# Query weights first on one DMA queue, small inputs on another, constant exponential and warm-ups at the start

## The diff under test

The DMA issues of the context, x and the mask move from SyncE to ScalarE, so the query weights are SyncE's first. ScalarE issues context, x and base, waits for a constant made by VectorE, takes its exponential into a tile that nothing reads, and issues the mask. In ORDER, the gate tanh (c.tanh), the picks copy (c.picks), the identity cast (g.ident), the mask steps and the eviction of v0 (c.v0) stand later. The warm-up matmuls are 18 ahead of cT instead of 17, 5 ahead of k0 instead of 2, and 6 ahead of a1, which had none.

```diff
 ORDER = """
-d.cstats d.cstats d.cstats c.picks g.ctx d.ctx A0.stats:0 c.tanh cT A0.stats:0 c.cT A0.stats:0 d.masks A0.rstd:0
-A0.stats:1 k0 d.masks A0.norm:0 v0 A0.stats:1 d.masks c.k0 A0.stats:1 d.masks A0.xT:0 A0.rstd:1 a1 A0.cxT:0 g.ident
-A0.norm:1 c.v0 a2 c.a1 a0 c.a2 a3 c.a0 A0.gate:0 c.a3 A0.xT:1 A0.s0:0 A0.cxT:1 A0.s1:0 A0.m0:0 A0.s2:0 A0.e0:0
+d.cstats d.cstats d.cstats g.ctx d.ctx A0.stats:0 cT A0.stats:0 c.cT A0.stats:0 A0.rstd:0
+A0.stats:1 k0 A0.norm:0 v0 A0.stats:1 c.k0 c.tanh A0.stats:1 A0.rstd:1 a1 A0.xT:0 A0.cxT:0 d.masks c.a1 c.picks a2 d.masks
+A0.norm:1 d.masks g.ident a0 c.a2 d.masks a3 c.v0 c.a0 A0.gate:0 c.a3 A0.xT:1 A0.s0:0 A0.cxT:1 A0.s1:0 A0.m0:0 A0.s2:0 A0.e0:0
...
 WARM = """
-cT=17 k0=2 w3sim=5 F1.xT:0=7 F1.out:0=3 F1.hT:1=10 F2.combT:1=9 F2.o0:1=4 A3.pb:0=6 F3.downT:0=9 F3.downT:1=8
+cT=18 k0=5 a1=6 w3sim=5 F1.xT:0=7 F1.out:0=3 F1.hT:1=10 F2.combT:1=9 F2.o0:1=4 A3.pb:0=6 F3.downT:0=9 F3.downT:1=8
...
+        first_exp = sb("first_exp", [P, 1])
...
         def _(sp):
             full, free, drained, wait = helpers(sp)
-            sp.dma_start(ctx[:, :], ctx_in).then_inc(s_c_loaded, 16)
-            sp.dma_start(x[:, :, :], x_in.rearrange("(t p) d -> p t d", p=P)).then_inc(s_x_loaded, 16)
-            sp.dma_start(mask_st[:, :], mask_in).then_inc(s_m_loaded, 16)
             for pack in list(PACKS)[1:]:
...
+            act.dma_start(ctx[:, :], ctx_in).then_inc(s_c_loaded, 16)
+            act.dma_start(x[:, :, :], x_in.rearrange("(t p) d -> p t d", p=P)).then_inc(s_x_loaded, 16)
             act.dma_start(W["pack_base"], packs["base"]).then_inc(loaded["base"], 16)
+            act.wait_ge(s_ones, 1)
+            act.activation(first_exp[:, :], ones_b[:, 0:1], Exp)
+            act.dma_start(mask_st[:, :], mask_in).then_inc(s_m_loaded, 16)
             act.wait_ge(loaded["base"], 16)
             run(stages)
```

## The computation

```python
xn = layer_norm(x, gamma)
ctx = layer_norm(context, ctx_gamma)
q = (xn @ Wq).reshape(b, n, heads, dim_head).transpose(0, 2, 1, 3) * scale
kv = ctx @ Wkv
k, v = (kv[..., :dim_head], kv[..., dim_head:])
sim = jnp.einsum('bhid,bjd->bhij', q, k)
sim = jnp.where((mask == 0)[:, None, None, :], -jnp.inf, sim)
attn = jax.nn.softmax(sim, axis=-1)
...
h = xn @ Wff1
```

## Where the time went without the edit

| what | us |
|---|---|
| time, median of 3 (138.61 to 139.47) | 138.86 |
| span of the profiled execution, slowest core (3) | 137.9 |
| spans of the other cores | 134.7 to 137.0 |
| TensorE busy, on core 3 | 123.4 (89%) |
| ScalarE busy, on core 3 | 65.1 (47%) |
| wait of the folds for the query weights, core 3 | 1.3 |
| issue to landing: query weights, 512 KB | 6.7 |
| issue to landing: base pack, 197 KB | 3.3 |
| issue to landing: x, 128 KB | 3.1 |
| issue to landing: mask, 38.5 KB | 4.7 |
| issue to landing: low pack, 261 KB | 21.8 |

### Its profile

How to read it: one execution, slowest core, us unless ns; L and a number is a source line. 1 busy time by engine, 2 the same in 40 slices (tenths; PEclk the granted TensorE clock), 3 DMA queues, 4 the chain that set the end, 5 groups by cost and what they waited for, 6 DMA issues and landing times.

```text
span 137.9 us, 2673 instructions; the slowest of 8 cores (134.7 to 137.9 us)
## 1 busy us (share of the span) xinstructions
PE 123.4 (89%) x851; PEld 98.9 (72%) x851; DVE 90.2 (65%) x347; ACT 65.1 (47%) x239; POOL 33.6 (24%) x58
## 2 busy tenths in 40 slices
PE   6849999999999999997698699799999998999781
PEld 4449468899999989984275465489997884689550
DVE  1530597685766586258788646963899968974641
ACT  3535795945537403063257326965333015974221
POOL 2320046202880001042800110551100011551310
PEclk9987999999999999999779978999999999999999
DMA  4799999930000000000000000000000000000000
GB/s 102 113 302 318 310 340 341 319 140 0 5 0 0 5 0 0 0 0 0 0 7 0 0 0 0 2 2 5 0 0 0 7 0 0 0 0 5 0 19 19
DMA packets 2389, 8.14 MB, mean 59 GB/s; under 512 B 507, under 2 KB 1224, under 8 KB 1992
## 3 DMA queue, kind: packets, MB, share of 16 engines
q1 hardware_dynamic: 2232, 7.77, 18.6%
q10 hardware_dynamic: 144, 0.20, 0.4%
HBM read 7.84 MB, written 0.13 MB: 58 GB/s over the span
## 4 chain that ended last, share of the span: by engine, by line
PE 64%; DVE 11%; issue 7%; ACT 7%; DMA 5%; POOL 3%; SPq 1%; POOLq 0%; DVEq 0%; ACTq 0%
PE psum_S L405 26%; PE psum_O L405 22%; PE psum_T L405 7%; PE psum_T L413 5%; DMA pack_wq<-in_w_wq 5%; ACT pr L947 4%; PE psum_X L405 2%; POOL rstd L1091 2%; DVE x L1318 2%; DVE stat L1275 1%; ACT pr L939 1%; PE psum_X L528 1%; DVE mv L1279 1%; POOL sim_sq L1096 1%; DVE xh L1289 1%
## 5 line engine op out<-in xcount | busy, mean ns | idle before, releaser
L1091 POOL TENSOR_TENSOR rstd<-ve,half 128x1 f32<-128x1 f32 x16 | 9.3, 584 | 60.8 <-DVE ve L1284 60.8
L1109 POOL TENSOR_TENSOR pr<-pr,ri 128x308 f32<-128x308 f32 x18 | 12.6, 712 | 23.7 <-DVE ri L1363 23.3
L947 ACT ACTIVATE pr<-psum_S,mx 128x77 f32<-128x77 f32 x48 | 15.1, 334 | 4.5 <-DVE mx L1343 4.4
L1343 DVE TENSOR_REDUCE mx<-psum_S 128x4 f32<-128x308 f32 x24 | 11.0, 470 | 9.4 <-PE psum_S L405 9.3
L405 PE MATMUL psum_O<-B,pT 128*128 128x128 f32 (+1 forms) x120 | 16.1, 277 | 0.3 <-ACT pT L955 0.2
L405 PE MATMUL psum_S<-xT,pack_top 128*128 128x128 f32 x120 | 16.0, 280 | 0.2 <-DVE hT L1541 0.2
L405 PEld LDWEIGHTS psum_O<-B,pT 128*128 128x128 f32 (+1 forms) x120 | 14.7, 192 | 0.8 <-ACT pT L955 0.6
L405 PEld LDWEIGHTS psum_S<-xT,pack_top 128*128 128x128 f32 x120 | 14.4, 192 | 0.7 <-issue 0.3
L955 ACT ACTIVATE pT<-psum_T 128x512 f32<-128x512 f32 (+1 forms) x18 | 9.4, 533 | 5.6 <-PE psum_T L413 5.6
L405 PE MATMUL psum_S<-A,xT 128*128 128x308 f32 x32 | 10.9, 443 | 0.4 <-ACT xT L931 0.4
L947 ACT ACTIVATION_READ_ACCUMULATOR pr<-psum_S,mx 128x1 f32 x48 | 10.3, 216 | 0.0
(11 more groups left out here) (243 smaller groups left out, 256.7 us busy)
## 6 DMA issues: line engine op xcount, KB each, us to landing
pack_top<-in_w_top SPq DMA_DIRECT2D x1, 1736.0 KB, 22.0
pack_top<-in_w_top SPq DMA_DIRECT2D x1, 1116.0 KB, 14.1
pack_top1b<-in_w_top1b SPq DMA_DIRECT2D x1, 1024.0 KB, 16.3
pack_ff<-in_w_ff SPq DMA_DIRECT2D x1, 768.0 KB, 9.5
pack_tern<-in_w_tern SPq DMA_DIRECT2D x1, 768.0 KB, 16.9
pack_att<-in_w_att SPq DMA_DIRECT2D x1, 521.5 KB, 18.2
pack_wq<-in_w_wq SPq DMA_DIRECT2D x1, 512.0 KB, 6.7
pack_wo<-in_w_wo SPq DMA_DIRECT2D x1, 512.0 KB, 10.3
```

The source lines that it names most:

```text
L947: last = act.activation(p[:, h, :], bank.tile[:, h * CTX:(h + 1) * CTX], Exp, bias=mx[:, t, head], accum_out=rs[:, t, head])
L1091: inc(pool.tensor_tensor(rstd[:, t:t + 1], ve[:, t:t + 1], half[:, :], ALU.pow), "rstd_ready")
L1109: inc(pool.tensor_tensor(p, p, inv, ALU.mult), f"normed_{k}_pool")
L1343: last = dve.tensor_reduce(mx[:, t, heads], s, AX.X, ALU.max, negate=True)
```

## On the chip

Change in run time: +9.6%.

| | before | after |
|---|---|---|
| time, median, us | 139.17 (138.61 to 139.72) | 152.95 (151.63 to 153.20) |
| ratio, 95% interval | | 1.0957 (1.0905 to 1.1009) |
| span of the profiled core | 137.9 (core 3) | 151.4 (core 4) |
| base pack landed, us | 4.0 (0.73 + 3.3) | 18.5 (1.83 + 16.7) |
| query weights landed | 8.9 (2.17 + 6.7) | 6.6 (0.74 + 5.8) |

The kernel became 9.6% slower, about 13.8 us. All of it is there before the first scores: their first exponential starts 14.1 us later. In some executions the cores of one die run at a lower clock and take some per cent longer; the ratios leave these out.

The account below looks back on a forecast made before the run. The query weights, issued fourth on SyncE's queue, were taken to hold the kernel, then folds at half clock. Start 1.4 plus clock 1.3 is 2.7 us, less 0.3 is 2.4; 138.86 - 2.4 is 136.4 us, range 135.0 to 138.1.

Parts of the forecast that it names:

- The step that failed: Start of the kernel: base weights issued about 1 us later, absorbed by equal slack in the context chain to 7.4 us.
- The way to the other side: At the start: base weights take 6.7 us instead of 3.3, land near 8.4; time about 139.5 us; slower given 0.06.
- The query weights: Start of the folds: three issues of 0.47 us removed ahead of these weights, landing near 7.4 us, 1.4 us gained.
- The clock: In the 16 folds: added warm-ups keep the clock full, about 2 us instead of 4.00; 1.3 us counted.
- ScalarE in the folds: At the folds' end: ScalarE sets it, picks copy (1.06 us) between evictions; 1.3 of the clock's 2 us counted.
- The low pack near 30 us: Near 30 us: VectorE's sim_sq waits for the low pack, at most about 1 us earlier; 0.3 us taken off the gain.

## Afterwards

### Why the prediction was wrong

The forecast was 136.4 us from 138.86; measured were 152.95 beside 139.17.

**The main cause.** The change moved context and x to ScalarE's DMA queue ahead of the base pack, whose identity and weights the first steps need, while SyncE's queue filled from 0.74 us on with nine packs in rows of 2 to 14 KB, 7.4 MB in all. The base pack landed at 18.5 us in place of 4.0, and everything after it came as much later: the first exponential of scores went from 14.87 to 28.98 us. With SyncE held back until the base pack had landed, it landed at 6.9 us and the kernel took 141.54 us; with the transfers put back alone, 140.19 us, where the kernel before took 139.30. Across four kernels that differ in little but the landings (base pack at 6.9, 11.1, 14.3 and 18.5 us) the first exponential followed it by 10.5 us each time, and the times were 141.54, 146.09, 148.99 and 152.95 us.

**The step that failed.** The prediction said that "the base weights are issued about 1 us later, but the context chain has that much slack". It moved the issue and left the 3.3 us to landing as they were. They became 16.7. The slack was not there either: the keys were written by 7.10 us before the change and the query weights were expected near 7.4, which leaves 0.3 us and not 1. About the time to landing two things were missing:

- Turns. From 7 to 16 us the 16 DMA engines served 369 short packets of ScalarE's queue and 362 long ones of SyncE's, about one for one. Sending x as 128 rows of 1 KB in place of 256 rows of 512 B, with the bytes unchanged, brought x 3.3 us and the base pack 4.2 us earlier. So short rows in a second queue pay by their number. The Trainium skill, on its page "DMA: Bandwidth & Descriptors", in the section "Queues, rings and completion order", has each engine go round the queues that have work, one whole packet at a time, and a packet is typically 9 to 17 descriptors there. The going round agrees with the counts of the trace. Turns of that length do not, if each row is a descriptor: the base pack's first row started at 11.18 us, and no engine had delivered its 8 rows of 88 ns each before 15.67.
- Start. x's first packet began at 6.60 us, 5.2 us after its issue. With SyncE's later packs issued only after ScalarE's base pack, x began at 3.45 and landed at 4.8 us. The base pack, also issued ahead, still landed at 11.1 us. So being issued early was enough for x and not for the base pack, which met the long packets. What held x back was not measured.

**The way to the other side was named and sized too small.** It had the base pack share the engines with the 512 KB of query weights, take 6.7 us and land near 8.4, for 139.5 us. With only the query weights beside it, the base pack took 5.1 us, landed at 6.9, and the kernel took 141.54 us. But all nine packs were queued, and none of the others was counted. The chain was also counted short, 2.1 us from the base pack to the folds where that run has 4.4: the change itself put more warm-up matmuls into it, and the picks copy behind it.

**The query weights.** Forecast 1.4 us earlier, near 7.4 us, they landed at 6.6, 2.3 us earlier. The direction was right and worth nothing, since no engine waited for them.

**The clock.** The prediction said that the added warm-ups fill the idle stretch and the folds double their speed. Put alone into the kernel before, they did: 2.33 us for the 16 folds instead of 4.00, granted clock 1.00 on every core. In the changed kernel they could not: TensorE was idle from 5.1 to 19.6 us, the clock was at 0.50 from 12 us on, and the warm-ups came after that stretch. The term was 1.3 us; the warm-ups alone brought the first exponential 1.07 us earlier on core 3, the slowest, and gave a ratio of 0.9936 (0.9894 to 0.9979), some 0.9 us.

**ScalarE in the folds.** The prediction charged the picks copy 0.7 of 2 us. With the transfers put back, the first exponential came 5.5 us after the first fold matmul on the six cores with full clock, with the warm-ups alone 4.3 to 5.2 us (4.63 on core 3). So the new order lost about 0.9 us of the clock's gain, and the kernel with order, warm-ups and exponential but the old transfers measured 1.0048 (1.0005 to 1.0092) of the kernel before: no gain, and half a per cent lost.

**The low pack near 30 us.** The prediction took 0.3 us off because VectorE's sim_sq would wait for the low pack. With the warm-ups alone six cores did wait there, 0.36 to 1.56 us, but it took nothing back: a core that waited 1.56 us and one that did not wait both took 120.6 us from the first exponential to the end. Before the change, too, core 6 waited 0.58 us there and kept its lead: 2.0 us ahead of core 3 at the first exponential, 2.1 at the end. What separates the cores behind the start is the granted clock late in the kernel. With the warm-ups alone, two cores with 0.82 on average from 64 to 83 us took 122.4 and 122.7 us, two with 1.00 took 120.6. The slowest core was one with a low stretch there, as it was before the change.

### What to carry to other kernels

A second DMA queue did not bring a second set of engines here: its rows and the other queue's went through the same full engines, about one for one. Before a small transfer that something waits for is moved there, count its rows and those ahead of it in its queue, and look at what the other queue will have issued by then; its old time to landing holds only for its old company. If it must go beside a stream of long rows, send what is waited for in few long rows, or let the stream start once it has landed. Putting one transfer first moves the delay to the next one: with the base pack first, that pack landed at 7.0 and x at 13.9 us. None of these was as fast as leaving the small transfers where they were (at best 1.3% slower). Put the copies that nothing waits for into an engine's idle time, and look again at that idle time when the order changes. And before a wait is charged against a gain, see whether the cores that have it end later than those that do not.

### What the runs showed of the hardware

- Two queues shared the DMA engines nearly one row for one row over 9 us (369 short rows against 362 long ones on core 4, 361 to 376 against 343 to 366 on the others), whatever their sizes, with the engines full all the while (share 0.97 to 1.02).
- A transfer issued at 1.39 us on one queue had its first packet at 6.60 us when two long transfers on the other queue had been issued before it and more came behind, and at 3.45 us when only one had and the next came after the base pack. The mechanism was not measured.
- On some cores the granted clock fell late in the kernel (0.82 on average from 64 to 83 us, with TensorE busy for 15.7 of these 19 us), and such a core ended about 2 us later. This was seen before the change and with the warm-ups alone, and not explained.
- With the base pack first, one core of eight had a span 6.7 us above the next (152.8 against 146.1), with a mean clock of 0.933. This was seen and not explained.
